# Cross-attention and a phase feed-forward on one core: the feed-forward products taken two halves at a time

## The chip, the cores and the metric

The kernel runs on 1 core of one Trainium2 chip. The metric is the time of one execution on the device, in microseconds (us). Before the change it is 1068.62 us, the median of 3 runs (1067.83 to 1068.67).

## The reference

For 4 batches of 2048 rows of 512 numbers, with a context of 128 rows of 384 numbers for each batch, all in float32:

```
x = x + attention(layernorm(x), ctx)     # 16 heads of 32, softmax over 128 context rows, then @ w_o + b_o
real = layernorm(x) @ cos(theta + theta_noise)
imag = layernorm(x) @ sin(phi + phi_noise)
x = x + sqrt(real * real + imag * imag)
```

## The kernel before, in words

The rows of x are cut into 32 tiles of 256 rows (T), each two halves of 128 rows (SUB = 2). A tile passes through a pipeline that is spread over several steps. In step `s`, which the function `step` writes out for each engine, tile s has its scores, exponentials and attended values; tile s+1 (`q_tile`) its queries and the row maxima of its scores; tile s+2 (`t1`) its first layer norm; tile s-1 (`x2_tile`) its output projection, residual and second layer norm; tile s-2 (`ffn`) its feed-forward products; tile s-3 (`done`) its square root, last addition and store. The steps run from -2 to 34; the order of the work on each engine is the order in which `step` writes it, engines wait for each other by counting semaphores, and every engine takes its instructions in that order.

Products with an accurate result are made of three passes: a number is split into a leading part and a remainder, and (leading, leading), (leading, remainder) and (remainder, leading) are accumulated. On TensorE, 4 blocks of 128 times 3 passes make 12 matmuls of 128x512 for one half of a tile. The feed-forward has four such groups for a tile: u = 0 and 1 are the two halves times the cosines, u = 2 and 3 the two halves times the sines. Results go to PSUM, which has 8 banks of 512 numbers a partition. The banks are shared by table:

```
VALUES_BANK = 2
Q_BANK = (0, 1)
WO_BANK = (0, 1)
FFN_BANK = (0, 1, 0, 1)
TR1_BANK = (2, 3)
TR2_BANK = (0, 1)
```

The attended values and their sums take banks 2 and 3, the scores and row maxima banks 4 to 7. In a middle step PE does: scores, first part (L989); output projection of both halves (L943, `wo`); values, first part (L1000); scores, second part; queries (L943, `wq`); values, second part; maximum scores, first half (L1019); 24 cosine products (L943, `wcos`); maximum scores, second half; 12 sine products; transposes of the row maxima (L1052); 12 sine products.

ScalarE (ACT) squares each of the four results out of its bank (`square`, L532). The two cosine squares have a place for each half in `sq_real`; the sine squares share one buffer, `sq_imag`, so the square u = 3 waits until VectorE (DVE) has added the square u = 2 to its cosine square (`add_squares`, L710). ACT then takes the root of both halves (L583), between two loads of function tables, and GpSimd (POOL) adds it to x (L463).

The layer-normed rows must be transposed. For most tiles this goes by way of memory: DVE transposes blocks of 32x32 (`transpose_blocks`, L727), SyncE (SP) issues 16 transfers that put the blocks in place (`move_blocks`, L350), ACT copies out the leading parts (`moved_hi`, L551) and DVE makes the remainders (`moved_lo`, L733). The first layer norm of tiles from 5 on and the second of tiles 2 to 30 go this way, the others by transposes on PE (L1036, `transposed_hi` L546, `transposed_lo` L721). SP also issues the store of the finished tile (L358) and, after this has landed, the load of a new one (L312).

Of the kernel before, what the change touches and what calls it, by code (L numbers as in the profile page):

```python
# [23 lines left out]
P = 128  # L24
# [8 lines left out]
SUB = T // P  # L33
# [25 lines left out]
FFN_BANK = (0, 1, 0, 1)  # L59
# [80 lines left out]
def xattn_ffn(nc, x, ctx_768, w_q, b_q, w_k, b_k, w_v, b_v, w_o, b_o, theta, phi, theta_noise, phi_noise, out):  # L140
    with ExitStack() as stack:
# [331 lines left out]
        def _(act):  # L473
# [35 lines left out]
            def step(s):  # L509
# [53 lines left out]
                if done.exists and not is_step(done, NT - 1):  # L563
                    square(done, 3)
# [16 lines left out]
                if done.exists and not is_step(done, NT - 1):  # L581
                    wait(act, sum_ready, done, SUB, SUB)
                    act.activation(sq_real[:, done.parity], sq_real[:, done.parity], ACT.Sqrt).then_inc(root_ready, SUB)  # L583
                    if s.exists:

                        act.preload_act_table_set(EXP_LN_SET)
# [27 lines left out]
                if ffn.exists:  # L614
                    square(ffn, 2)
                if is_step(ffn, NT - 1):
                    last_roots(0)
                    square(ffn, 3)
                    last_roots(1)
# [15 lines left out]
        def _(dve):  # L635
# [36 lines left out]
            def step(s):  # L672
# [208 lines left out]
                if done.exists and not is_step(done, NT - 1):  # L881
                    add_squares(done, 1)
# [41 lines left out]
                if ffn.exists:  # L924
                    add_squares(ffn, 0)
                if is_step(ffn, NT - 1):
                    last_result(0)
                    add_squares(ffn, 1)
                    last_result(1)
# [8 lines left out]
        def _(pe):  # L938
# [30 lines left out]
            def step(s):  # L969
# [55 lines left out]
                def feed_forward(tile, u, k_tiles=range(FT)):  # L1025
                    w, weights = u % SUB, wcos if u < SUB else wsin
                    last = product3(bank[:, FFN_BANK[u], :], lambda a, f: xt2[:, tile.parity, a, f, P * w:P * (w + 1)],
                                    lambda b, f: weights[:, b, f], k_tiles)
                    if FT - 1 in k_tiles:
                        last.then_inc(ffn_mm, 1)  # L1030
# [32 lines left out]
                def first_feed_forwards():  # L1063
# [9 lines left out]
                    feed_forward(ffn, 0)  # L1073
# [4 lines left out]
                    feed_forward(ffn, 1)  # L1078
# [25 lines left out]
                if x2_tile.exists:  # L1104
                    if is_step(x2_tile, 0):
                        pe.wait_ge(wlo_ready, 2)
                    wait(pe, att_ready, x2_tile, HALVES, HALVES)
                    wait(pe, sq_done, done, 2 * SUB, 3)
                    output_projection(0)
                    if is_step(s, 1) or is_step(s, 2):  # L1110
                        row_transposes(q_tile)
                    wait(pe, sq_done, done, 2 * SUB, 4)
                    output_projection(1)
                if s.exists:
                    if is_step(s, 0):
                        pe.wait_ge(v_ready, NB)
                    wait(pe, att_done, s, HALVES, 0)
                    if not rows1_moved(q_tile):
                        wait(pe, xt1_ready, q_tile, 2, 2)
# [26 lines left out]
                if ffn.exists:  # L1146
                    if is_step(ffn, 0):
                        pe.wait_ge(trig_lo, ANGLE_TILES)
                    wait(pe, sq_done, ffn, 2 * SUB, 1)
                    if not rows2_moved(x2_tile):  # L1150
                        wait(pe, xt2_ready, x2_tile, 2, 1)
                    feed_forward(ffn, 2)
# [3 lines left out]
                if t1.exists and not rows1_moved(t1) and not is_step(s, 0) and not is_step(s, 1):  # L1156
                    wait(pe, att_done, s, HALVES, HALVES)
                    row_transposes(t1)
# [3 lines left out]
                if q_tile.exists:  # L1162
                    maxima_transposes()
                if ffn.exists:
                    wait(pe, sq_done, ffn, 2 * SUB, 2)
                    if not rows2_moved(x2_tile):
                        wait(pe, xt2_ready, x2_tile, 2, 2)
                    feed_forward(ffn, 3)
# [27 lines left out]
```

## Time and profile before

| | |
|---|---|
| median of 3 runs | 1068.62 us |
| the profiled execution | 1067.56 us, of which the span from its first to its last instruction is 1065.6 us |
| PE busy | 1028.2 us, 96% of the span, 9148 matmuls |
| DVE busy | 823.0 us, 77% |
| ACT busy | 547.9 us, 51% |
| POOL busy | 295.9 us, 28% |
| chain of work that ended last | PE 90%, DVE 4%, all else under 2% each |
| L943, cosines and sines | 768 matmuls each, 189.3 and 193.9 us |

A busy PE is a PE that has a matmul in hand; since matmuls overlap, the mean duration of one (402 ns for 128x512) is longer than the distance between two starts. "PEld" is the loading of the stationary operand. The granted clock is a share of 2.4 GHz: 1.00 is that level, 0.50 is 1.2 GHz, and a value between comes from a stretch that has both.

### The profile page before, as it was taken

To read this page: it belongs to the slowest core of one execution; us is meant where nothing else is said; L and a number is where in the kernel's file an instruction comes from. 1 tells how busy PE (TensorE), PEld (TensorE's weight loads), DVE (VectorE), ACT (ScalarE), POOL (GpSimd) and SP (SyncE) were. 2 spreads that over 40 slices of the span, in tenths; PEclk is the share of its full clock that TensorE was granted. 3 is DMA by queue.
4 is the path that set the end of the run, shared out by engine and by line. 5 is a ranking of instruction groups with operands and counts; after the bars stand their busy time and mean duration, and the time that the engine had idled before them with its cause. 6 is when DMAs were issued, how large, how long until landed. Compare 5 with 4: busy or idle time off the path is not lost.

```text
span 1065.6 us, 22916 instructions
## 1 busy us (share of the span) xinstructions
PE 1028.2 (96%) x9148; PEld 799.8 (75%) x9148; DVE 823.0 (77%) x1259; ACT 547.9 (51%) x873; POOL 295.9 (28%) x303
## 2 busy tenths in 40 slices
PE   7877899999999999999999999999999999999997
PEld 4556688777777777877778777777777877778765
DVE  5999778787887788788778777887788788777552
ACT  4643555544555554445555544555554445555432
POOL 5564223211233332123333211233332123331110
PEclk9988999999999999999999999999999999999999
DMA  9200012222222122222221222222122222221111
GB/s 341 69 16 21 21 41 56 74 72 79 78 73 63 48 73 73 75 81 73 68 61 55 74 72 81 76 74 63 48 74 73 76 81 73 69 59 41 32 48 40
DMA packets 58554, 73.62 MB, mean 69 GB/s; under 512 B 16848, under 2 KB 46032, under 8 KB 58448
## 3 DMA queue, kind: packets, MB, share of 16 engines
q1 hardware_dynamic: 58448, 72.16, 22.1%
q8 instruction: 72, 1.18, 0.4%
q14 instruction: 34, 0.28, 0.1%
HBM read 25.96 MB, written 16.78 MB: 40 GB/s over the span
## 4 chain that ended last, share of the span: by engine, by line
PE 90%; DVE 4%; issue 1%; POOL 1%; SPq 1%; DMA 1%; ACT 1%; POOLq 0%; ACTq 0%; DVEq 0%
PE bank L943 68%; PE bank L1000 11%; PE bank L989 7%; PE bank L1019 3%; SPq L350 1%; DVE rowmax L704 1%; DVE xn L677 1%; DMA xres<-n_L_ffn_theta_noise_dram 1%; PE bank L1052 1%; PE bank L1036 1%; PE bank L958 0%; POOL sq_real L411 0%; DVE xres L646 0%; DVE probs L646 0%; DVE xt L721 0%
## 5 line engine op out<-in xcount | busy, mean ns | idle before, releaser
L943 PE MATMUL bank<-wsin,xt 128*128 128x512 f32 x768 | 193.9, 402 | 0.5 <-DVE xt L721 0.5
L943 PE MATMUL bank<-wcos,xt 128*128 128x512 f32 x768 | 189.3, 402 | 3.1 <-DVE xres L697 2.4
L943 PE MATMUL bank<-wo,att_t 128*128 128x512 f32 x768 | 190.9, 404 | 0.7 <-DVE att_t L766 0.7
L943 PE MATMUL bank<-xt,wq 128*128 128x256 f32 x1536 | 190.9, 283 | 0.0
L423 POOL TENSOR_TENSOR vareps<-meanvar,eps 128x2 f32<-128x2 f32 x64 | 20.8, 325 | 608.4 <-DVE meanvar L685 608.4
L943 PEld LDWEIGHTS bank<-xt,wq 128*128 128x128 f32 x1536 | 184.2, 188 | 4.8 <-issue 0.5
L943 PEld LDWEIGHTS bank<-wo,att_t 128*128 128x128 f32 x768 | 143.7, 191 | 37.8 <-issue 0.9
L943 PEld LDWEIGHTS bank<-wcos,xt 128*128 128x128 f32 x768 | 142.8, 189 | 38.7 <-issue 2.8
L943 PEld LDWEIGHTS bank<-wsin,xt 128*128 128x128 f32 x768 | 139.5, 188 | 32.7 <-issue 1.1
L704 DVE TENSOR_REDUCE rowmax<-bank 128x16 f32<-128x2048 f32 x64 | 145.5, 2274 | 16.1 <-PE bank L1019 16.1
L516 ACT ACTIVATE probs<-bank 128x512 f32<-128x512 f32 x256 | 131.5, 600 | 21.6 <-PE bank L989 21.6
L430 POOL TENSOR_TENSOR xres<-xres,bo_row 128x512 f32<-128x512 f32 x64 | 108.7, 1721 | 30.6 <-DVE xn L677 30.6
L532 ACT ACTIVATE sq_real<-bank 128x512 f32<-128x512 f32 x64 | 38.3, 598 | 143.8 <-PE bank L943 143.8
L532 ACT ACTIVATE sq_imag<-bank 128x512 f32<-128x512 f32 x64 | 38.4, 600 | 134.7 <-PE bank L943 134.7
L463 POOL TENSOR_TENSOR xres<-xres,sq_real 128x512 f32<-128x512 f32 x62 | 78.3, 1284 | 89.2 <-ACT sq_real L583 89.2
L559 ACT ACTIVATE qt<-bank,bq_col 128x256 fp32r<-128x256 f32 x128 | 53.8, 471 | 93.9 <-PE bank L943 93.9
L677 DVE TENSOR_SCALAR xn<-xres,meanvar,rstd 128x512 f32<-128x512 f32 x128 | 72.2, 585 | 33.7 <-POOL rstd L425 33.5
L733 DVE TENSOR_TENSOR xt<-xn,xt 128x1024 fp32r<-128x1024 f32 x56 | 67.5, 1205 | 25.4 <-ACT xt L551 25.4
L710 DVE TENSOR_TENSOR sq_real<-sq_real,sq_imag 128x512 f32<-128x512 f32 x64 | 43.4, 678 | 56.0 <-ACT sq_imag L532 56.0
L742 DVE SCALAR_TENSOR_TENSOR qt<-bank,bq_col,qt 128x256 fp32r<-128x256 f32 x128 | 55.6, 477 | 40.2 <-ACT qt L559 40.2
L1000 PE MATMUL bank<-probs,v_sb 128*32 128x256 f32 x1024 | 81.8, 391 | 2.3 <-ACT probs L516 2.3
L1000 PE MATMUL bank<-probs,ones 128*32 128x256 f32 x1024 | 80.2, 385 | 0.0
(121 smaller groups left out, 1272.4 us busy)
## 6 DMA issues: line engine op xcount, KB each, us to landing
xn<-angles SPq DMA_DIRECT2D x896, 32.0 KB, 1.8
xres<-in_x_dram SPq DMA_DIRECT2D x32, 512.0 KB, 3.6
out_dram<-xres SPq DMA_DIRECT2D x31, 512.0 KB, 2.9
probs<-in_L_xattn_w_q_dram SPq DMA_DIRECT2D x1, 1024.0 KB, 9.2
probs<-in_ctx_dram SPq DMA_DIRECT2D x1, 768.0 KB, 4.4
v_sb<-in_L_xattn_w_k_dram SPq DMA_DIRECT2D x1, 768.0 KB, 6.2
xres<-in_L_ffn_theta_dram SPq DMA_DIRECT2D x2, 256.0 KB, 7.6
xres<-n_L_ffn_theta_noise_dram SPq DMA_DIRECT2D x2, 256.0 KB, 7.7
```

Of the source, the lines that this page charges most:

```text
L430: last = pool.tensor_tensor(xres[:, tile.slot, w], xres[:, tile.slot, w], bo_row[:], ALU.add)
L463: pool.tensor_tensor(xres[:, done.slot, w], xres[:, done.slot, w], sq_real[:, done.parity, w], ALU.add).then_inc(result_ready, 1)
L516: act.activation(probs[:, h, j].rearrange("p i t -> p (i t)"), bank[:, HEAD_BANK + j], ACT.Exp, scale=SCALE).then_inc(exp_done, 1)
L532: act.activation(sq_real[:, tile.parity, u] if u < SUB else sq_imag[:], bank[:, FFN_BANK[u], :], ACT.Square).then_inc(sq_done, 1)
L559: last = act.activation(qt[:, 0, g], bank[:, Q_BANK[k], T * i:T * (i + 1)], ACT.Identity, bias=bq_col[:, g:g + 1])
L677: last = dve.tensor_scalar(xn[:, part, w], xres[:, tile.slot, w], meanvar[:, r, 0:1], rstd[:, r:r + 1], ALU.subtract, ALU.mult)
L704: dve.tensor_reduce(rowmax[:, w].rearrange("p (j e) -> p j e", j=HG)[:, :, 0:NG], bank[:, HEAD_BANK:HEAD_BANK + HG].rearrange("p j (g k) - ...
L733: dve.tensor_tensor(xt[:, 1].rearrange("p f (w i a) -> p (f w) i a", w=SUB, a=BLOCK), moved[part].rearrange("p (i g a) -> p g i a", i=BLOC ...
L742: last = dve.scalar_tensor_tensor(qt[:, 1, g], bank[:, Q_BANK[k], T * i:T * (i + 1)], bq_col[:, g:g + 1], qt[:, 0, g].bitcast(F32), ALU.ad ...
L943: last = pe.matmul(out_, left(a, f), right(b, f), start=(f == 0 and n == 0), stop=(f == FT - 1 and n == 2))
L989: last = pe.matmul(bank[:, HEAD_BANK + j, T * i:T * (i + 1)], left, right, start=(n == 0), stop=(n == 3), tile_position=(HD * j, 0))
L1000: last = pe.matmul(bank[HD * j:HD * (j + 1), VALUES_BANK + i, T * part:T * (part + 1)], ones[:] if part else v_sb[:, s.batch, HD * n:HD * ...
```

## The change

Both halves of a tile now go through the cosines together: `feed_forward_pair` gives each block and pass of the weights to half 0 and then to half 1, into banks 0 and 1 in turn, so that the two results are ready one matmul apart. Then both halves go through the sines in the same manner, into banks 2 and 3, those of the attended values, in two parts of 12 matmuls with the transposes of the row maxima between them. So PE waits ahead of the sines until DVE has read the attended values (`att_done`), no longer until the cosines' squares are done, and ahead of the next step's first values until both sine squares are done. ACT's square u = 2 moves from the end of its tile's step to the start of the next, where u = 3 was, and u = 3 moves behind the exponentials and the copy of the second rows; in the last tile's step both stay. DVE's first addition of squares moves to the next step too, directly in front of the second. In the first feed-forward step the transposes of the first rows and of the row maxima go ahead of all sines, and the sines wait until the first rows' remainders are made, since these transposes use banks 2 and 3 too.

```
-FFN_BANK = (0, 1, 0, 1)
+FFN_BANK = (0, 1, 2, 3)
...
                 if done.exists and not is_step(done, NT - 1):
-                    square(done, 3)
+                    square(done, 2)
...
                 if done.exists and not is_step(done, NT - 1):
+                    square(done, 3)
                     wait(act, sum_ready, done, SUB, SUB)
...
-                if ffn.exists:
+                if is_step(ffn, NT - 1):
                     square(ffn, 2)
-                if is_step(ffn, NT - 1):
                     last_roots(0)
...
                 if done.exists and not is_step(done, NT - 1):
+                    add_squares(done, 0)
                     add_squares(done, 1)
...
-                if ffn.exists:
+                if is_step(ffn, NT - 1):
                     add_squares(ffn, 0)
-                if is_step(ffn, NT - 1):
                     last_result(0)
...
+                def feed_forward_pair(tile, weights, banks, k_tiles):
+                    for f in k_tiles:
+                        for n, (a, b) in enumerate(((0, 0), (0, 1), (1, 0))):
+                            for w in range(SUB):
+                                last = pe.matmul(bank[:, banks[w], :], xt2[:, tile.parity, a, f, P * w:P * (w + 1)],
+                                                 weights[:, b, f], start=(f == 0 and n == 0), stop=(f == FT - 1 and n == 2))
+                                if f == FT - 1 and n == 2:
+                                    last.then_inc(ffn_mm, 1)
...
-                    feed_forward(ffn, 0)
                     if q_tile.exists:
                         wait(pe, q_ready, q_tile, 2, 2)
                         if not rows2_moved(x2_tile):
                             wait(pe, xt2_ready, x2_tile, 2, 2)
-                    feed_forward(ffn, 1)
+                    feed_forward_pair(ffn, wcos, FFN_BANK[0:2], range(FT))
...
-                    wait(pe, sq_done, done, 2 * SUB, 3)
+                    wait(pe, sq_done, done, 2 * SUB, 1)
                     output_projection(0)
...
-                    wait(pe, sq_done, done, 2 * SUB, 4)
+                    wait(pe, sq_done, done, 2 * SUB, 2)
                     output_projection(1)
...
                     wait(pe, att_done, s, HALVES, 0)
+                    wait(pe, sq_done, done, 2 * SUB, 2 * SUB)
...
-                    wait(pe, sq_done, ffn, 2 * SUB, 1)
-                    if not rows2_moved(x2_tile):
-                        wait(pe, xt2_ready, x2_tile, 2, 1)
-                    feed_forward(ffn, 2)
+                    wait(pe, att_done, s, HALVES, HALVES)
+                    if is_step(ffn, 0):
+                        row_transposes(t1)
+                        maxima_transposes()
+                        wait(pe, xt1_ready, t1, 2, 2)
+                    feed_forward_pair(ffn, wsin, FFN_BANK[2:4], range(0, 2))
...
-                if q_tile.exists:
+                if q_tile.exists and not is_step(ffn, 0):
                     maxima_transposes()
                 if ffn.exists:
-                    wait(pe, sq_done, ffn, 2 * SUB, 2)
-                    if not rows2_moved(x2_tile):
-                        wait(pe, xt2_ready, x2_tile, 2, 2)
-                    feed_forward(ffn, 3)
+                    feed_forward_pair(ffn, wsin, FFN_BANK[2:4], range(2, FT))
```

How the instructions then stand is shown at three places; the names in brackets are the semaphores for which an instruction waits. First ACT around the turn of a middle step, before. `sq_imag<-bank` is a sine square, `probs<-bank` an exponential, the two `xt<-xn` are the copies of the first rows (`rows1_in`) and of the second rows (`rows2_in`), `sq_real<-sq_real` the root.

```order
L532 ACTIVATE sq_imag<-bank 128x512 [waits sum_ready,ffn_mm]
L622 ACTIVATE negmax<-bank 128x256 [waits maxt_mm]
L551 ACTIVATE xt<-xn 128x1024 [waits rows1_in,q_mm]
L532 ACTIVATE sq_imag<-bank 128x512 [waits sum_ready,ffn_mm]
L516 ACTIVATE probs<-bank 128x512 [waits pv_mm,st_mm] x4
L551 ACTIVATE xt<-xn 128x1024 [waits rows2_in,ffn_mm]
L583 ACT_TABLE_LOAD [waits sum_ready]
```

And ACT at the same place now:

```order
L622 ACTIVATE negmax<-bank 128x256 [waits maxt_mm]
L551 ACTIVATE xt<-xn 128x1024 [waits rows1_in,q_mm]
L532 ACTIVATE sq_imag<-bank 128x512 [waits sum_ready,ffn_mm]
L516 ACTIVATE probs<-bank 128x512 [waits pv_mm,st_mm] x4
L551 ACTIVATE xt<-xn 128x1024 [waits rows2_in,ffn_mm]
L532 ACTIVATE sq_imag<-bank 128x512 [waits sum_ready,ffn_mm]
L584 ACT_TABLE_LOAD [waits sum_ready]
```

One sine square has left the place ahead of the negated maxima, and one now stands behind the copy that waits for `rows2_in`.

Second, DVE at the start of a middle step, before: layer-norm statistics, the addition of squares, the normalisation, the block transposes, the remainders of the second rows, and the residual.

```order
L685 BN_AGGR meanvar<-stats 128x2
L710 TENSOR_TENSOR sq_real<-sq_real,sq_imag 128x512 [waits sq_done]
L677 TENSOR_SCALAR xn<-xres,meanvar,rstd 128x512 [waits xt1_ready,rstd1_ready]
L677 TENSOR_SCALAR xn<-xres,meanvar,rstd 128x512
L727 STREAM_TRANSPOSE angles<-xn 128x4x4x32 [waits xn1_ready,rows1_in]
L727 STREAM_TRANSPOSE angles<-xn 128x4x4x32
L733 TENSOR_TENSOR xt<-xn,xt 128x1024 [waits xt2_hi]
L697 TENSOR_TENSOR xres<-bank,xres 128x512 [waits wo_mm,xb_ready]
```

And DVE there now:

```order
L685 BN_AGGR meanvar<-stats 128x2
L710 TENSOR_TENSOR sq_real<-sq_real,sq_imag 128x512 [waits sq_done] x2
L677 TENSOR_SCALAR xn<-xres,meanvar,rstd 128x512 [waits xt1_ready,rstd1_ready]
L677 TENSOR_SCALAR xn<-xres,meanvar,rstd 128x512
L727 STREAM_TRANSPOSE angles<-xn 128x4x4x32 [waits xn1_ready,rows1_in]
L727 STREAM_TRANSPOSE angles<-xn 128x4x4x32
L733 TENSOR_TENSOR xt<-xn,xt 128x1024 [waits xt2_hi]
L697 TENSOR_TENSOR xres<-bank,xres 128x512 [waits wo_mm,xb_ready]
```

Both additions now stand here; the first one came from the end of the step before, behind the row maxima.

Third, PE in the first feed-forward step (s = 2), before, from the cosines on; `bank<-ident,xn` are the transposes of the first rows, `bank<-ident,rowmax` those of the row maxima, and the other 12 sine products follow.

```order
L943 MATMUL bank<-wcos,xt 128x512 [waits xt2_ready,q_ready,x2_ready,trig_lo]
L943 MATMUL bank<-wcos,xt 128x512 x11
L943 MATMUL bank<-wcos,xt 128x512 [waits xt2_ready,q_ready]
L943 MATMUL bank<-wcos,xt 128x512 x11
L1019 MATMUL bank<-kt,qt 128x128 [waits max_ready]
L1019 MATMUL bank<-kt,qt 128x128 x15
L943 MATMUL bank<-wsin,xt 128x512 [waits xt2_ready,sq_done,trig_lo]
L943 MATMUL bank<-wsin,xt 128x512 x11
L1036 MATMUL bank<-ident,xn 128x128 [waits xn1_ready,att_done]
L1036 MATMUL bank<-ident,xn 128x128 x7
L1052 MATMUL bank<-ident,rowmax 128x128 [waits max_ready]
L1052 MATMUL bank<-ident,rowmax 128x128
```

And PE there now:

```order
L1029 MATMUL bank<-wcos,xt 128x512 [waits xt2_ready,q_ready,x2_ready,trig_lo]
L1029 MATMUL bank<-wcos,xt 128x512 x23
L1019 MATMUL bank<-kt,qt 128x128 [waits max_ready]
L1019 MATMUL bank<-kt,qt 128x128 x15
L1038 MATMUL bank<-ident,xn 128x128 [waits xn1_ready,att_done,trig_lo]
L1038 MATMUL bank<-ident,xn 128x128 x7
L1054 MATMUL bank<-ident,rowmax 128x128 [waits max_ready]
L1054 MATMUL bank<-ident,rowmax 128x128
L1029 MATMUL bank<-wsin,xt 128x512 [waits xt1_ready]
L1029 MATMUL bank<-wsin,xt 128x512 x23
```

The cosines have one wait in place of two, for both remainders of the queries and of the second rows, and both kinds of transposes stand ahead of 24 sine products in one piece, which wait for `xt1_ready`.

## Rows read from the trace of the kernel before

**Rows 1.** Stretches: length; busy us of PE, PEld, DVE, ACT, POOL; granted clock.
```profile
125.66:970.73 845.07, 845.07 (x7726) 664.73 (x7718) 674.06 (x1036) 445.36 (x710) 217.87 (x216) 1.00 0.23 68
```

**Rows 2.** Timeline, PE, a middle step: start, us, engine, line, operation, shape, count.
```profile
509.53 0.63 PE L989 MATMUL bank<-qt,kt 32*128 32x256 f32 x12
...
527.87 5.87 PE L943 MATMUL bank<-wcos,xt 128*128 128x512 f32 x24
...
540.27 0.63 PE L989 MATMUL bank<-qt,kt 32*128 32x256 f32 x12
```

**Rows 3.** Timeline, PE: two of the cosine products of that step, six apart.
```profile
529.84 0.40 PE L943 MATMUL bank<-wcos,xt 128*128 128x512 f32 x1
...
531.24 0.40 PE L943 MATMUL bank<-wcos,xt 128*128 128x512 f32 x1
```

**Rows 4.** Timeline, ACT in that step: exponentials, copy of the second rows.
```profile
510.81 2.07 ACT L516 ACTIVATE probs<-bank 128x512 f32<-128x512 f32 x4 [0.57 <-PE bank L989]
512.73 1.08 ACT L551 ACTIVATE xt<-xn 128x1024 fp32r<-128x1024 f32 x1
```

**Rows 5.** Timeline, DVE in that step; in brackets idle before and what ended it.
```profile
511.15 0.66 DVE L710 TENSOR_TENSOR sq_real<-sq_real,sq_imag 128x512 f32<-128x512 f32 x1
512.67 1.01 DVE L677 TENSOR_SCALAR xn<-xres,meanvar,rstd 128x512 f32<-128x512 f32 x2 [0.86 <-POOL rstd L425]
513.78 1.30 DVE L727 STREAM_TRANSPOSE angles<-xn 128x512 f32<-128x512 f32 x2
...
520.79 0.55 DVE L677 TENSOR_SCALAR xn<-xres,meanvar,rstd 128x512 f32<-128x512 f32 x1 [0.33 <-POOL rstd L425]
...
524.10 0.87 DVE L742 SCALAR_TENSOR_TENSOR qt<-bank,bq_col,qt 128x256 fp32r<-128x256 f32 x2
```

**Rows 6.** Timeline, POOL in that step: bias, later the second deviation.
```profile
513.76 3.59 POOL L430 TENSOR_TENSOR xres<-xres,bo_row 128x512 f32<-128x512 f32 x2 [1.12 <-DVE xn L677]
...
520.06 0.70 POOL L425 TENSOR_TENSOR rstd<-vareps,minus_half 128x2 f32<-128x2 f32 x1
```

**Rows 7.** SP's waits from 160 to 958 us: total us, times, longest us.
```profile
SPq L350 <- DVE angles L727: 158.2, 26, 7.1
SPq L312 <- DMA out_dram<-xres: 63.3, 25, 4.2
```

**Rows 8.** The page's DMA issues: count, size, median us from issue to landing.
```profile
xn<-angles SPq DMA_DIRECT2D x896, 32.0 KB, 1.8
```

**Rows 9.** Timeline, PE in step 2 (first feed-forward) and the start of 3.
```profile
127.39 5.84 PE L943 MATMUL bank<-wcos,xt 128*128 128x512 f32 x24
133.16 0.67 PE L1019 MATMUL bank<-kt,qt 32*128 32x128 f32 x16
...
137.53 0.38 PE L1052 MATMUL bank<-ident,rowmax 128*128 128x128 f32 x2
...
140.64 0.62 PE L989 MATMUL bank<-qt,kt 32*128 32x256 f32 x12
```

**Rows 10.** Timeline, DVE in step 2.
```profile
128.30 0.69 DVE L721 TENSOR_TENSOR xt<-bank,xt 128x512 fp32r<-128x512 f32 x1 [3.43 <-ACT xt L546]
...
134.34 2.28 DVE L704 TENSOR_REDUCE rowmax<-bank 128x16 f32<-128x2048 f32 x1
...
138.86 1.29 DVE L721 TENSOR_TENSOR xt<-bank,xt 128x512 fp32r<-128x512 f32 x2 [0.67 <-ACT xt L546]
```

**Rows 11.** Timeline, PE: sines of step 31, cosines of 32 and 33.
```profile
1019.11 5.87 PE L943 MATMUL bank<-wsin,xt 128*128 128x512 f32 x24
...
1032.99 7.39 PE L943 MATMUL bank<-wcos,xt 128*128 128x512 f32 x24 [2.41 <-DVE xres L697]
...
1048.90 5.88 PE L943 MATMUL bank<-wcos,xt 128*128 128x512 f32 x24 [0.69 <-ACT sq_imag L532]
```

**Rows 12.** Timeline, DVE in step 31: the last reading of the attended values.
```profile
1021.99 0.69 DVE L758 SCALAR_TENSOR_TENSOR att<-bank,rden 128x512 f32<-128x512 f32 x1
```

**Rows 13.** Timeline, ACT at the end: the last square.
```profile
1060.41 0.60 ACT L532 ACTIVATE sq_imag<-bank 128x512 f32<-128x512 f32 x1 [0.81 <-PE bank L943]
```

More of the change, by code:

```diff
@@ L1023, in scores_for_max @@
                     last.then_inc(smax_mm, 1)
[L1025 to L1030, printed above, removed]
+                def feed_forward_pair(tile, weights, banks, k_tiles):
[6 more added lines that the diff above has]
+                                    last.then_inc(ffn_mm, 1)
                 def transposes(part, k, banks, done):
@@ L1155, in step @@
                     k_product(1)
-                if t1.exists and not rows1_moved(t1) and not is_step(s, 0) and not is_step(s, 1):
+                if t1.exists and not rows1_moved(t1) and not is_step(s, 0) and not is_step(s, 1) and not ffn.exists:
                     wait(pe, att_done, s, HALVES, HALVES)
```

## Prediction

> **What bounds the kernel now.** I read the profile from the bound inwards: the busy times of the long middle stretch, then one step of it engine by engine, then SP's own waits, and last the first and the last feed-forward steps, which differ from the rest. From 125.66 to 970.73 us TensorE (PE) is busy for 845.07 of 845.07 us, with a granted clock of 1.00, the 2.4 GHz level [rows 1]. In that stretch only cheaper PE work or a new PE wait can move the time. A step takes 30.74 us: its first scores start at 509.53, the next step's at 540.27 [rows 2]. So there are two questions: does a product get cheaper in pairs, and does PE, which waits for nothing now, wait for something afterwards?
>
> **The products themselves.** They stay 1,536 products of 128x512 with as many weight loads. New are that two banks take turns and that two neighbours read the same cosines or sines. Before, the bank changes once in a group of 24 cosines, behind the twelfth. Six starts across that change lie 531.24 - 529.84 = 1.40 us apart, 0.233 each [rows 3]; the whole group has about (5.87 - 0.40)/23 = 0.238 [rows 2, 3]. So a change of bank costs nothing there, and the first product in a bank, which adds to nothing, is not cheaper. Neighbours with one moving operand stand nowhere in this trace, so I bound them: the columns alone take 512/2.4 GHz = 0.213 us, and products that did not overlap at all would take the 0.40 us that one lasts [rows 3]. That is -31 to +256 us over 1,536. The nearest row is the group with its change of bank: I take 0.
> The Trainium skill, "TensorE: Matmul & The Clock Gate", section "Back-to-back issue gap", gives N/2.4 + 2.5 ns between full-clock matmuls, about 216 ns for 512 columns. This trace does not agree for the products as they stand, with 233 ns [rows 3]. If pairing brought them to the page's figure, 1,536 x 17 ns = 26 us would come off PE's own work, an estimate; the second rival is about such a gain.
>
> **What moves on ACT and DVE.** PE's waits for the cosine squares ahead of the sines go. They are worth nothing in the middle, where PE has no idle time [rows 1]. In exchange both sine halves end together at the step's end. The third square takes the place of the fourth at the next step's start; the fourth goes behind four exponentials and behind the copy of the second rows (L551), which waits for transfers. DVE's second addition of squares then stands ahead of nearly all of DVE's step, and DVE works in order. Queued behind it are the normalisation and block transposes of the first rows (SP waits for them), the residuals, the normalisation of the second rows and the query remainders (PE waits for these). In the times of the middle step:
> - ACT's copy ends at 512.73 + 1.08 = 513.81 [rows 4]. ACT starts its next instruction about 0.1 us before the last one ends (the copy started 0.15 before 510.81 + 2.07). The fourth square, 0.60 us [rows 13], ends at 514.3.
> - The addition starts 0.03 later; the normalisation starts about 0.6 behind it (an addition takes 0.66) at 514.92 instead of 512.67 [rows 5]. The shift is 2.25 us.
> - POOL takes the normalised rows' bias, then the last result, then the second deviation, from 513.76 to 520.06 + 0.70 = 520.76, without a pause [rows 6], and DVE uses it at 520.79 [rows 5]. Shifted: 523.04.
> - From there DVE does not wait until the first query remainders end at 524.10 + 0.87 = 524.97 [rows 5]; shifted, 527.22. The second pair of remainders takes another 0.8: 528.02.
> - The cosine products start at 527.87 [rows 2]. The second remainders used to be needed only by the second half, 2.8 us later; the pair needs both. PE starts at 528.05, 0.18 us late.
> Steps 4 to 29, 26 of them, move both kinds of rows: 26 x 0.18 = **4.7 us**. The bounds are 0, if the handovers overlap 0.2 us more than I allow, and 0.55 a step, if they take 0.4 more: 0 to 14 us. The residuals shift too, but stay ahead of the queries. DVE's end of step loses an addition and the wait in front of it, so the shift does not reach the next step that way.
>
> **SP's ring.** The transfer for which ACT's copy waits is now part of a ring through SP: blocks of the first rows, the store, its landing, a load, blocks of the second rows, landing, copy, square, addition, normalisation, transposes, and SP again. SP waits for DVE's transposes 158.2/26 = 6.08 us a step [rows 7], so its own part takes 24.66. The rest: landing 1.8 us from issue [rows 8], some 1.2 behind the end of the last issue; copy to square 0.97; square and handover 0.63; addition 0.6; normalisation and transposes 513.78 + 1.30 - 512.67 = 2.41 [rows 5]; 0.2 for the other handovers: 6.0. The ring takes 30.7 us against 30.74, or 30.92 with the new wait: on the average it just fits. But the wait for the store is 63.3/25 = 2.5 us in the mean and 4.2 at most [rows 7]; where the long one falls, over 1 us passes to PE. For a few such steps I take **1.5 us**, an estimate between 0 and 10.
>
> **The first feed-forward step (2).** The cosines wait for both remainders of the second transposes: they started at 127.39 [rows 9], and the second remainder ends at 128.30 + 0.69 = 128.99 [rows 10], 1.64 us later. The maximum scores behind them end at 133.8 [rows 9] + 1.64 = 135.5, the row maxima (2.28 us, before from 134.34 on [rows 10]) at 137.8. The transposes of the first rows and of the maxima now stand ahead of all sines, which wait for the first rows' remainders. From the maxima's transposes to the last remainder it took 138.86 + 1.29 - 137.53 = 2.62 us [rows 9, 10]. So the sines start at 140.4, and 24 products at 5.8 us [rows 2] end at 146.2, where step 3 began at 140.64 [rows 9]: **+5.6 us**; 3.5 if a part overlaps, 7.5 if the pause lowers the clock.
>
> **The last steps.** In step 31 the sines came at 1019.11 [rows 11], right behind the second values. Those fill the banks that the sines now want, until DVE has read them at 1021.99 + 0.69 = 1022.68 [rows 12]: 3.6 us. Of this a part is hidden, since PE waited 2.41 us ahead of the cosines at 1032.99 [rows 11]. Now the sines end at 1028.5, the output projection (5.8) at 1034.3, the residual 0.7 later: the cosines start at 1035.0, **+2.0 us**. The low clock that follows a pause (7.39 us for 24 cosines, not 5.87 [rows 11]) I take as paid once, as now. In step 33 the cosines wait for a fourth square, now one addition and one square later, less the 0.23 by which the first half ends sooner: 0.66 + 0.60 - 0.23 + 0.07 = **+1.1 us** on the 0.69 there [rows 11]. At the very end the first half's square, addition and root, which lay beside the last sines [rows 13], come behind them: 0.60 + 0.66 + 0.6 - 0.23 + 0.07 = **+1.7 us**.
>
> **Sum.** 4.7 + 1.5 + 5.6 + 2.0 + 1.1 + 1.7 = 16.6 us. The profiled execution took 1067.56 us (span 1065.6): 1084.2. The median of the runs shown lies 1.06 higher, 1068.62, so I forecast **1085 us**.
>
> **Rivals.** First, the ring or DVE's chain binds harder than I make it: SP at its slow end, with a store of 4.2 in each step, would make the ring 30.7 + 1.7 = 32.4, 26 x 1.7 = 44 us; half of that with the other terms gives 1069 + 22 + 10 = 1101. For it: the ring has nothing to spare. Against: most store waits are short. Chance 0.20. Second, on the other side, pairs are cheaper because neighbours share the moving operand. It decides only if SP's ring is shorter too, since at 30.7 us a ring holds the step whatever PE saves; then the ends alone still give 1069 + 10.4 - 1 = 1078, slower. If the ring also lost 0.65 us, as where SP's pause falls well below its mean of 6.08, the step would be 30.1: 1069 + 10.4 - 17 = 1062. Against: rows 3, and two changes at once. Chance 0.04. Third, DVE's chain arrives in time and only the ends and the ring remain: 1069 + 11.9 = 1081, or 1079 without the ring; chance 0.12. Fourth, pauses lower the clock step by step: 1.5 us [rows 11] x 26 = 39, 1124. Against: pauses of 0.2 us are far from the 2.41 that preceded the low clock. Chance 0.02. The Trainium skill, same page, section "A second HAM failure mode: psum-queue depth-cycling", tells of such a kernel, one that cycles through PSUM banks and lets PE pause between groups; the granted clock of 1.00 while banks change in every group [rows 1] does not bear it out here. Fifth, the start and end waits are hidden and nothing is seen: 1069, chance 0.02.
>
> **How the numbers follow.** The forecast itself has 0.62, with a range of 1078 to 1092 of its own. 1075 to 1100 takes in the third rival and most of the first and leaves out about 0.15. A measurement of this kernel tells about 0.2% from no change. Faster 0.05 (the second rival and a little for what I overlook), same 0.03, slower 0.92.
>
> **What would show it.** PE idle ahead of the cosines, about 0.2 us a step, released by DVE's query remainders (L742), and a step of 30.9; starts of neighbouring products still 0.233 apart; DVE's second addition waiting for the fourth square at the step's start; SP's wait for DVE below 6 us; step 3 starting near 146; a PE wait ahead of the sines of step 31. I am wrong if the starts come closer than 0.233, if PE waits for the residuals or the second rows instead, or if the step stays at 30.74.

## The result and the profile after

The changed kernel takes 1099.18 us, the median of 4 runs (1095.29 to 1102.03), against 1068.64 for the kernel before: a ratio of 1.0281, 95% interval 1.0255 to 1.0306. It is slower, as forecast, but by 30.5 us where 16.6 were worked out. The profiled execution is the shortest of the four (1095.29 us, span 1093.3), so the trace shows 27.7 us of the 30.5; the rest has no trace.

The page of the profile: PE's line, then the chain of work that ended last, by engine, and the beginning of it by line. Before, PE alone had 90% of that chain; now it runs through SP's issuing of the moves (L350), the store's landing, DVE and POOL.

```profile
PE 1033.3 (95%) x9148; PEld 805.5 (74%) x9148; DVE 814.8 (75%) x1259; ACT 544.7 (50%) x873; POOL 296.2 (27%) x303
...
PE 35%; SPq 23%; DVE 12%; issue 9%; DMA 8%; POOL 8%; ACT 5%; ACTq 0%; DVEq 0%; POOLq 0%
SPq L350 22%; PE bank L1029 21%; PE bank L943 6%; DMA out_dram<-xres 4%; POOL xres L430 4%; DVE xn L677 4%; DMA xn<-angles 3%; PE bank L989 3%; PE bank L1000 2%; POOL xres L463 2%; DVE qt L742 2%; ACT probs L516 2%; ACT sq_imag L532 1%; ACT xt L551 1%; PE bank L1019 1%
```

I cut the span at three starts on PE: the second part of the scores in step 2, and the first scores of steps 3 and 31. "Step 2" below runs from that second part to the start of step 3, "middle" is steps 3 to 30, "end" is from step 31 on. All are differences of starts in the traces; what lies ahead of the first cut differs by up to 3 us between profiles of kernels that are alike there.

```
kernel                        step 2   middle     end    median us
before                         28.58   860.83   64.13     1068.64
after                          36.86   875.94   68.65     1099.18
e1 square ahead of the copy    38.06   860.90   67.15     1083.41
e2 same, but as late           37.56   868.24   68.61     1088.98
e3 only sines in pairs         34.73   871.14   68.41     1090.32
e4 ends undone                 28.66   878.82   66.41     1087.87
e5 ends undone, square ahead   28.68   860.83   65.15     1069.49
e6 e1 with spare products      36.06   860.83   68.61     1081.32
e7 load issued by ACT          36.91   869.80   68.67     1090.62
```

So step 2 costs 8.3 us, the middle 15.1 and the end 4.5. Up to 1.5 us of what the figures for step 2 differ by are the granted clock: behind the same wait of 1.50 us the 24 cosine products took 5.85 us at 1.00 after the change and in e7, but 7.38 to 7.39 us at 0.77 in e1, e2 and e6.

In the middle PE no longer works throughout (the row of windows that answers to [rows 1]: 863.42 of 875.94 us busy), and three waits have come, all for DVE. Columns of the second view: who waited for whom, us in total, times, longest.

```profile
148.71:1024.65 875.94, 863.42 (x7897) 681.78 (x7896) 674.66 (x1050) 453.68 (x727) 220.52 (x218) 1.00 0.22 67
```

```profile
PE bank L1029 <- DVE qt L742: 5.9, 26, 0.2
PE bank L1000 <- DVE att L758: 3.7, 13, 0.4
PE bank L943 <- DVE xres L697: 2.7, 8, 0.7
```

The first is the wait of the forecast. Here it is in a middle step in which it is the only one, PE's, DVE's and ACT's timeline, in the place of [rows 2, 4, 5] (start, busy us, engine and line; idle time before it and who ended it):

```profile
491.81 0.63 PE L989 MATMUL bank<-qt,kt 32*128 32x256 f32 x12
...
510.47 5.84 PE L1029 MATMUL bank<-wcos,xt 128*128 128x512 f32 x24 [0.23 <-DVE qt L742]
...
522.86 0.63 PE L989 MATMUL bank<-qt,kt 32*128 32x256 f32 x12
```

```profile
495.01 1.08 ACT L551 ACTIVATE xt<-xn 128x1024 fp32r<-128x1024 f32 x1
495.96 0.62 ACT L532 ACTIVATE sq_imag<-bank 128x512 f32<-128x512 f32 x1
```

```profile
496.61 0.69 DVE L710 TENSOR_TENSOR sq_real<-sq_real,sq_imag 128x512 f32<-128x512 f32 x1 [2.79 <-ACT sq_imag L532]
497.22 1.00 DVE L677 TENSOR_SCALAR xn<-xres,meanvar,rstd 128x512 f32<-128x512 f32 x2
...
508.67 1.66 DVE L742 SCALAR_TENSOR_TENSOR qt<-bank,bq_col,qt 128x256 fp32r<-128x256 f32 x4
```

DVE stands still for 2.79 us until the fourth square has come from behind the copy; the query remainders at the other end of its chain end at 510.33, and PE starts the cosines at 510.47. A step with this wait alone takes 31.04 to 31.06 us, 0.30 more than 30.75; over 26 steps that is 7.8 us. The other 7.3 of the 15.1 stand in steps that are longer still: 13 of the 26 take 31.28 us or more, the longest 32.11. That one, and SP in the step before it:

```profile
635.35 0.58 SPq L358 DMA_DIRECT2D out_dram<-xres  x1
640.39 0.34 SPq L312 DMA_DIRECT2D xres<-in_x_dram  x1
```

```profile
652.16 1.06 ACT L551 ACTIVATE xt<-xn 128x1024 fp32r<-128x1024 f32 x1 [0.96 <-DMA xn<-angles]
```

```profile
647.86 0.63 PE L989 MATMUL bank<-qt,kt 32*128 32x256 f32 x12
...
658.60 5.94 PE L943 MATMUL bank<-xt,wq 128*128 128x256 f32 x48 [0.71 <-DVE xres L697]
664.82 0.64 PE L1000 MATMUL bank<-probs,v_sb 128*32 128x256 f32 x8 [0.28 <-DVE att L758]
...
667.58 5.84 PE L1029 MATMUL bank<-wcos,xt 128*128 128x512 f32 x24 [0.23 <-DVE qt L742]
...
679.96 0.63 PE L989 MATMUL bank<-qt,kt 32*128 32x256 f32 x12
```

From the end of the store's issue to the load SP waits 640.39 - 635.35 - 0.58 = 4.46 us. The moves of the second rows behind it land later, ACT waits 0.96 for them, the copy comes 4.30 us into the step instead of 3.20, and PE waits 0.71 for residuals and 0.28 for attended values besides.

A store's wait is not the only thing that makes a step long. Of the 13, five follow a store wait of 3.4 to 4.5 us on SP (most are 2.3), six a landing of the second rows 2.3 to 2.9 us behind the last issue (most are 1.2), and two a step in which SP took 22.0 us to issue its 32 moves (21.5 or less in the others). Three store waits of 2.9 to 3.2 us are followed by no long step.

### The profile page after: what moved, and what is told of

Read it like the earlier page. It is cut to its first block, busy times and chain, and to the rows that moved or that the text cites. A ratio compares the mean times of both kernels' runs of the same rounds, so it can differ in the third digit from the quotient of the medians.

```text
span 1093.3 us, 22937 instructions
## 1 busy us (share of the span) xinstructions
PE 1033.3 (95%) x9148; PEld 805.5 (74%) x9148; DVE 814.8 (75%) x1259; ACT 544.7 (50%) x873; POOL 296.2 (27%) x303
## 3 DMA queue, kind: packets, MB, share of 16 engines
q1 hardware_dynamic: 58448, 72.16, 21.5%
## 4 chain that ended last, share of the span: by engine, by line
PE 35%; SPq 23%; DVE 12%; issue 9%; DMA 8%; POOL 8%; ACT 5%; ACTq 0%; DVEq 0%; POOLq 0%
SPq L350 22%; PE bank L1029 21%; PE bank L943 6%; DMA out_dram<-xres 4%; POOL xres L430 4%; DVE xn L677 4%; DMA xn<-angles 3%; PE bank L989 3%; PE bank L1000 2%; POOL xres L463 2%; DVE qt L742 2%; ACT probs L516 2%; ACT sq_imag L532 1%; ACT xt L551 1%; PE bank L1019 1%
## 5 line engine op out<-in xcount | busy, mean ns | idle before, releaser
L1029 PE MATMUL bank<-wsin,xt 128*128 128x512 f32 x768 | 197.8, 409 | 5.8 <-DVE att L758 3.6
L1029 PE MATMUL bank<-wcos,xt 128*128 128x512 f32 x768 | 187.1, 399 | 10.1 <-DVE qt L742 5.9
L1029 PEld LDWEIGHTS bank<-wsin,xt 128*128 128x128 f32 x768 | 142.8, 192 | 39.2 <-DVE att L758 4.0
L532 ACT ACTIVATE sq_real<-bank 128x512 f32<-128x512 f32 x64 | 34.7, 595 | 163.2 <-PE bank L1029 163.2
L989 PEld LDWEIGHTS bank<-qt,kt 32*128 32x128 f32 x1536 | 56.0, 188 | 26.1 <-issue 24.3
L727 DVE STREAM_TRANSPOSE angles<-xn 128x512 f32<-128x512 f32 x112 | 72.8, 688 | 2.8
```

The source lines that it names most:

```text
L727: last = dve.transpose(stage[part].rearrange("p (j f w a) -> p f j w a", j=BLOCKS, f=FT, w=SUB)[:, :, :, w], xn[:, part, w].rearrange("p ( ...
L989: last = pe.matmul(bank[:, HEAD_BANK + j, T * i:T * (i + 1)], left, right, start=(n == 0), stop=(n == 3), tile_position=(HD * j, 0))
L1029: last = pe.matmul(bank[:, banks[w], :], xt2[:, tile.parity, a, f, P * w:P * (w + 1)], weights[:, b, f], start=(f == 0 and n == 0), stop=( ...
```

## The experiments

**First, where the middle goes.** Theory: a chain from ACT's copy of the second rows through the fourth square to DVE, closed into a ring by SP. Rival: the pairs themselves, or the later sine squares.

e1 puts the fourth square ahead of the copy:

```
                     for k in range(HG):
                         exps(k)
+                if done.exists and not is_step(done, NT - 1):
+                    square(done, 3)
                 if rows2_moved(ffn):
                     ...
-                    square(done, 3)          # behind the copy
```

> Pairs as in the change, but ACT's fourth square stands ahead of the copy of the second rows, not behind it, so that it waits for no transfer. Theory (ring and late remainders): of the 27.7 us that the profiled execution of the changed kernel is slower, 15.1 lie in the middle steps, both parts because the fourth square stands behind that copy; DVE's chain comes about 0.95 us earlier than in the changed kernel and the ring through SP is cut, so every middle step is 30.75 us again, PE has no idle ahead of the cosines, the start (+8.1) and the end (+4.5) stay: about 1080 to 1081 us, and repeated runs agree within 2 us. Rival A (DVE's chain alone, no ring): the same. Rival B (the alternating products or their banks cost time themselves): 1094 to 1100 us with steps of 31.0 and more.

Measured 1083.41 us (1.0135, 1.0121 to 1.0149). Windows of e1, same columns as [rows 1]:

```profile
160.00:985.00 825.00, 825.00 (x7594) 649.34 (x7587) 654.15 (x1016) 433.08 (x696) 215.10 (x213) 1.00 0.24 70
```

PE has no idle time and the middle takes 860.90, against 860.83 before: the whole loss of the middle hangs on where this one square stands. What is left of e1's loss is step 2 (+9.5 us) and the end (+3.0); the rest lies ahead of the first cut. The time is 2.4 us over the upper figure expected, and none of that is in the middle: in this trace the cosines of step 2 have the low clock too, and the stretch ahead of the first cut is 2.7 us longer than before.

e2 keeps the square ahead of the copy but delays it by two idle copies, so that the square is as late as after the change (4.16 us into a step, 4.15 after) and no longer waits for a transfer:

```
+                        act.activation(spare[:], spare_in[:], ACT.Copy)            # 512 wide
+                        act.activation(spare[:, 0:192], spare_in[:, 0:192], ACT.Copy)
                     square(done, 3)
```

> As the run before, but with two idle copies on ACT of about 0.95 us together ahead of the fourth square in the steps that move both kinds of rows, so that it comes as late as in the changed kernel, while it waits for no transfer. Theory: only the late query remainders are left, every middle step 30.98 to 31.1 us alike, about 1086 to 1089 us, repeated runs within 2 us. Rival A (no ring): as slow as the changed kernel, 1094 to 1100 us, since the fourth square is as late. Rival B: 1094 to 1100 us as well.

Measured 1088.98 us (1.0192, 1.0177 to 1.0208). PE's waits in e2:

```profile
PE bank L1037 <- DVE qt L750: 6.0, 26, 0.2
```

The wait for the query remainders is all there is; every step takes 31.01 to 31.03 us, none is longer, though long store waits (8 of over 2.6 us, the longest 4.3) and late landings (up to 3.2 us behind the last issue) stand in this trace too. Lateness alone costs 7.4 us in the middle; the uneven steps need the path through the transfers, and the rivals, for whom e2 would have stayed with the changed kernel, fall.

e3 is the other way about: the changed kernel with its cosines again one half after the other, so that the second remainders are not needed early.

```
-                    feed_forward_pair(ffn, wcos, FFN_BANK[0:2], range(FT))
+                    feed_forward(ffn, 1)     # and feed_forward(ffn, 0) ahead of the wait for the second query remainders
```

> The cosines as before the change, one half after the other, the second half alone waiting for the second query remainders; the sines in pairs and all else as in the change. Theory: the constant wait of 0.23 to 0.29 us ahead of the cosines goes, but the ring still binds, in more steps than now since the step itself is shorter; middle steps of 30.75 to 32 us, uneven, mean 31.0 to 31.2; 1 to 5 us less than the changed kernel, 1089 to 1096 us, repeated runs several us apart. Rival A (DVE's chain, no ring): about 15 us less, 1080 to 1083 us. Rival B: half the middle loss, about 7 us less, from the cosines no longer alternating.

Measured 1090.32 us (1.0201, 1.0183 to 1.0218). PE's waits in e3:

```profile
PE bank L943 <- DVE xres L697: 4.5, 7, 1.0
PE bank L1000 <- DVE att L758: 3.8, 14, 0.4
```

The wait for the query remainders is gone, and the steps are as uneven as after the change (up to 32.17; the middle is 10.3 us over the kernel before). So either loss stands without the other; but the two alone, 7.4 in e2 and 10.3 here, are more than the 15.1 of both together, so they overlap.

e5 has the square ahead of the copy and pairs only for tiles 1 to 28; the first and the last three tiles run as before the change:

```
+LAST_PAIRED = NT - 4
+def paired(t):
+    return 1 <= t.c <= LAST_PAIRED
```

> Pairs only for tiles 1 to 28, the fourth square ahead of the copy of the second rows; tile 0 and tiles 29 to 31 go through the feed-forward as before the change. Theory: nothing of the loss is left and a pair is neither cheaper nor dearer than two groups: 1067.5 to 1069.5 us, the same as the kernel before. Rival B (products in pairs cost time): 1075 us or more. If neighbours with one moving operand were cheaper: 1066 us or less.

Measured 1069.49 us, the median of 11 runs, against 1068.63 for 15 of the kernel before: 1.0006 (0.9997 to 1.0015). With PE busy throughout,

```profile
160.00:985.00 825.00, 825.00 (x7545) 649.19 (x7546) 652.96 (x1012) 436.47 (x699) 214.21 (x212) 1.00 0.23 69
```

a step of pairs takes 30.75 us, as one without. Products in pairs are neither cheaper nor dearer.

**Then the ends.** e4 takes only the ends out of the changed kernel; the square stays behind the copy (its diff is that of e5 without the moved square).

> The changed kernel, with tile 0 and tiles 29 to 31 taken out of the pairs: their products run one half after the other, as before the change, and only tiles 1 to 28 are paired, with the fourth square still behind the copy of the second rows. Theory: start and end costs (8.1 us at the start and 4.5 at the end in the profile after, 12.6 together) go, and the steps in the middle stay as uneven as they are, between 31.04 and 32.1 us with a mean near 31.3 and up to 31.5: 1083 to 1088 us. Rival: the late start sets the ring through SP off badly for the rest of the run, and without it the ring settles, so that every middle step is near 31.04: 26 x 0.29 = 7.6 us above the kernel before, 1075 to 1078. Second rival: the middle is held by the ring whatever the ends do, and time saved at the start is only waited off later: 1092 or more.

Measured 1087.87 us (1.017, 1.0152 to 1.0189). Step 2 is back at 28.66. The end is not quite: 2.3 us of its 4.5 stay, since PE now waits 3.75 us for the residual ahead of the cosines of step 32 (2.41 before [rows 11]) and these then take 8.34 us (7.39). The middle stays uneven, with 878.82 us and steps up to 32.43, so neither rival holds: the uneven steps do not come from the late start, and what the start saves is not waited off. In the profile the ring even costs 10.2 us here (878.82 - 860.83 - 7.8).

e6 asks why the sines of step 2 take so long. It adds to e1 spare products in PE's pauses:

```
+                        wait(pe, sq_done, ffn, 2 * SUB, 1)
+                        spare_products(5)     # ahead of the maxima's transposes
                         maxima_transposes()
+                        spare_products(9)     # ahead of the sines
```

> The kernel with the fourth square ahead of the copy of the second rows, and 14 spare products of 128x512 added in the first feed-forward step (2): 5 behind the cosines, where TensorE waited for the scores' maxima, and 9 ahead of the sines, where it waited for the first rows' remainders; their bank is overwritten by the next scores. Theory: the sines of that step took 7.7 to 8.3 us instead of 5.9 because the pauses ahead of them had lowered the granted clock; with TensorE kept at work there the clock stays at the 2.4 GHz level, the 24 sines take about 5.9 us, and the time is 2 to 4 us under the kernel with the square first (1083.4): 1079 to 1081.5. Rival: the sines are slow for where they write, the banks of the attended values, or for their operands, which have only just been written: still about 8 us with a full clock, and 1083 to 1085 us.

Measured 1081.32 us (1.0113, 1.0096 to 1.0129); the interval overlaps that of e1 a little, so the time alone does not settle it. The rows do, with one trace of each kernel. PE's timeline and the windows (the figure behind POOL's is the granted clock), first both of e1, then both of e6:

```profile
145.21 7.72 PE L1030 MATMUL bank<-wsin,xt 128*128 128x512 f32 x24 [2.29 <-DVE xt L722]
```

```profile
145.20:152.85 7.65, 7.64 (x24) 5.82 (x24) 1.39 (x4) 0.12 (x1) 0.89 (x2) 0.73 0.00 0
```

```profile
144.46 5.87 PE L1030 MATMUL bank<-wsin,xt 128*128 128x512 f32 x24 [0.17 <-DVE xt L722]
```

```profile
140.12:150.26 10.14, 9.76 (x45) 7.06 (x43) 4.29 (x7) 1.50 (x4) 0.89 (x2) 1.00 0.00 0
```

Same operands, same banks, same 24 products, and the same cosines ahead of them (7.38 us in both): 7.72 us behind a pause at a clock of 0.73, 5.87 without the pause at 1.00. It is the clock, not where the sines write. More work for PE made step 2 shorter, 36.06 us instead of 38.06.

**Last, is the store's wait in the ring?** e7 is the changed kernel with the load issued by ACT, so that SP goes from the store straight on to the second rows; the fourth square stays where the change put it.

```
-                if load.c > 3 and load.exists:
+                if load.c > 3 and load.exists and not act_loads(load):     # on SP
                     load_x(load)
...
+                if load.exists and act_loads(load):                        # on ACT
+                    act.wait_ge(out_stored[load.slot], 16 * (load.c // NX))
+                    act.dma_start(xres[:, load.slot], x_tiles[load.batch, load.chunk]).then_inc(x_loaded[load.slot], 16)
```

> The changed kernel, with the load of each later tile's input (from tile 8 on) issued by ACT, ahead of the squares of the cosines, instead of by SP between the store and the moves of the second rows. The load still waits for the store, but SP does not wait for it any more, so the wait for the store (70.1 us over 26 steps in the profile after, 2.7 a step and up to 4.4) drops out of the ring through SP, while the fourth square stays behind the copy of the second rows. Theory: the uneven steps come from this ring, which the store's wait fills up; with it out the steps from 9 on are all near 31.04 us, TensorE keeps its wait of 0.2 for the second query remainders in each, the waits for the residuals and the attended values go, and 7 to 11 us come off: 1088 to 1092 us, about where the kernel with the square cut loose from the copy stands (1089). Rival: not the store but the late landings of the rows' moves make steps long, whatever else stands in the ring: still steps of 31.6 and more where a landing takes over 2 us, and 1095 to 1100. Second rival: ACT itself is now held up by the store's wait ahead of the cosines' squares, and the sines' start slips: over 1100.

Measured 1090.62 us (1.0208, 1.0191 to 1.0225), 8.6 under the changed kernel. SP's waits and PE's in e7:

```profile
SPq L316 <- DMA out_dram<-xres: 4.6, 2, 2.3
```

```profile
PE bank L1037 <- DVE qt L750: 5.9, 26, 0.2
PE bank L951 <- DVE xres L705: 0.3, 1, 0.3
PE bank L1008 <- DVE att L766: 0.3, 1, 0.3
```

Every step since the load left SP takes 31.04 to 31.11 us; the one of 31.70 follows right behind the last load on SP. Landings of over 2.2 us behind the last issue still come, six of them, two of these of second rows (2.5 and 2.7 us), and no step is longer for them: with 2.3 us or more of store wait out of it, the ring has room for a late landing, and the first rival falls. ACT's wait holds nothing up: behind the load it still waits 5.15 us for PE before the squares of the cosines, so the second falls too. e2 cuts the ring at the square, e7 at the store, and either takes the uneven steps away: the ring is shown, and the store's wait in it.

## Why the prediction was right in its sign, and where it missed

- **The products: 0, right.** Pairs leave a group of 24 at 5.84 us (5.87 before), and e5 puts the whole kernel at 1.0006 of the one before (0.9997 to 1.0015). The Trainium skill ("TensorE: Matmul & The Clock Gate", "Back-to-back issue gap") gives the 216 ns that the prediction cites as the gap of an isolated matmul, and about 131 ns for a sustained stream of weight loads and matmuls of 512 columns. This trace agrees with neither, in pairs or before: (5.84 - 0.40)/23 = 0.237 us.
- **The late query remainders: mechanism right, size low.** 0.18 a step was worked out; PE's wait is 0.23 and the step 0.30 longer, 7.8 us instead of 4.7. The path was the one named, and DVE's part of it came as forecast: the normalisation starts 497.22 - 491.81 = 5.41 us into the step, against 512.67 - 509.53 = 3.14 before [rows 2, 5], a shift of 2.27 (2.25 forecast), and the remainders end 18.52 us into it (18.49). Too low was the last handover: PE starts 0.14 us behind the remainders, where 0.03 was allowed.
- **SP's ring: the step that failed.** The text put the ring at 30.7 to 30.9 us, "on the average it just fits", and took 1.5 us "for a few such steps". It measured 7.3 in the profile, 8.6 as the difference of medians to e7, 10.2 to e2. The mechanism was right and inside the bounds of 0 to 10, or at their edge; the mis-sized term is the number of late steps, half of the 26 and not a few. The sum worked with the store's mean wait of 2.5 and the usual landing of 1.2 behind the last issue, for a ring without slack, and then looked for long store waits alone. Those stand ahead of five of the 13 long steps; late landings and slow issuing, which the sum held at their usual sizes, stand ahead of the other eight. And no short piece wins anything back: none of steps 4 to 29 is under 31.04.
- **Range and rival: luck in both.** 1099.18 is outside the forecast's own 1078 to 1092 and only 0.8 us inside the stated 1075 to 1100, with single runs up to 1102.03. It is 2 us from the first rival's figure (1101), and that rival had the mechanism; but its 22 us for the ring are two to three times what was measured, and step 2 and the remainders made up the rest. Of the 11.1 us by which the trace is over the sum, the ring has 5.8, the remainders 3.1 and step 2 2.5; the end is 0.3 under. I gave the rival 0.20; a ring that "just fits" deserved more. The chances of the forecast and the five rivals add up to 1.02.
- **Step 2: path right, clock left out.** The cosines came 1.51 us later (1.64 forecast), the transposes of the maxima at 137.75 (137.8), the sines at 140.47 (140.4). Then PE's timeline and the windows after:

```profile
128.90 5.85 PE L1029 MATMUL bank<-wcos,xt 128*128 128x512 f32 x24 [1.50 <-DVE xt L721]
...
137.75 0.44 PE L1054 MATMUL bank<-ident,rowmax 128*128 128x128 f32 x2 [1.38 <-DVE rowmax L704]
140.47 8.32 PE L1029 MATMUL bank<-wsin,xt 128*128 128x512 f32 x24 [2.29 <-DVE xt L721]
148.71 0.63 PE L989 MATMUL bank<-qt,kt 32*128 32x256 f32 x12
```

```profile
139.06:145.90 6.84, 5.43 (x13) 4.28 (x14) 2.73 (x6) 0.52 (x2) 0.89 (x2) 0.50 0.00 0
```

The clock is 0.50, the 1.2 GHz level, for 6.84 us, and the sines take 8.32 instead of 5.87: +8.1 at the start of step 3 (8.3 from the first cut on), where 5.6 was taken and "7.5 if the pause lowers the clock" was named. I had the price and chose the case without it, though [rows 11] show a low clock behind a pause of 2.41 us; here three pauses make 5.2.

- **The last steps: path right, sizes near.** PE's timeline after, in the place of [rows 11]:

```profile
1045.91 7.42 PE L1029 MATMUL bank<-wsin,xt 128*128 128x512 f32 x24 [3.56 <-DVE att L758]
...
1059.77 5.84 PE L1029 MATMUL bank<-wcos,xt 128*128 128x512 f32 x24 [0.83 <-issue]
...
1074.86 5.87 PE L1029 MATMUL bank<-wcos,xt 128*128 128x512 f32 x24 [1.88 <-ACT sq_imag L532]
```

The sines of step 31 wait 3.56 (3.6 forecast), and now they take the low clock (7.42) that the cosines of step 32 had: paid once, as said, only elsewhere. With these 1.55 us put aside the parts, counted from the start of step 31, are +2.05 to the cosines of step 32 (2.0), +0.73 to those of step 33 (1.1) and +1.74 behind them (1.7); 4.5 together, 4.8 forecast.

- **The other rivals** did not come about. Pairs were not cheaper. Pauses of 0.2 to 0.7 us did not lower the clock: 1.00 over the whole middle, with PE waiting in nearly every step, once to three times in 31 us. The Trainium skill (same page, "A second HAM failure mode: psum-queue depth-cycling") tells of a kernel whose clock fell for frequent short pauses between groups; the pauses of this middle did not do that.
- **The signs.** One was wrong: SP's wait for DVE did not fall below 6 us; without the one short wait of 0.3 us for second rows in step 29 it rose to 172.6/26 = 6.64, because the steps became longer. A ring that binds shows at its lowest pauses, not in their mean: in steps 4 to 29 none of these 26 is under 5.95 us, and seven stand at 5.95 or 5.96, in the very steps that follow a long store wait or slow issuing. That is the 6.0 that the prediction added up for the ring's other part; before the change the pauses went down to 5.03. PE's waits for the residuals, named as a sign of being wrong if they came instead, came besides, in 8 steps.

SP's waits after, in the place of [rows 7]:

```profile
SPq L350 <- DVE angles L727: 172.9, 27, 7.8
SPq L312 <- DMA out_dram<-xres: 70.1, 26, 4.4
```

What stays open: 3.9 us between the profiled execution and the median of the changed kernel, which no trace shows. Two parts vary between traces: the ring (7.3 here, 10.2 in e4) and the clock at the start and end (1.5 us in step 2 alone). The record has a mean granted clock of 0.984 for the profiled execution and 0.979 to 0.980 for the other three, so the clock is likely to have a share; how much each has was not measured.

## What to carry to other kernels

When an edit closes a loop of waits, size it by the slow end of each of its pieces and not by their means: in a loop without slack a long store wait, a late landing or slow issuing each made steps longer here, and nothing gave time back. Before grouping products, look at what stands behind the later consumers on their in-order engines: here one 0.6 us square behind a copy that waits for a transfer cost 15 us, and moving it ahead gave these back. At starts and ends, count the clock behind the new pauses as a term of its own.

## What the runs showed of the hardware that I had not expected

Long landings and long store waits come with instruction fetches. The transfers between 634 and 641 us of the trace after, around the store that took 5.0 us to land, and those between 666 and 672, around the next one, with 2.9:

```profile
q8 instruction: 1, 0.02, 1.6%
...
out_dram<-xres SPq DMA_DIRECT2D x1, 512.0 KB, 5.0
```

```profile
q8 instruction: 1, 0.02, 0.9%
...
out_dram<-xres SPq DMA_DIRECT2D x1, 512.0 KB, 2.9
```

Queue 8 carries 72 packets of 16 KB in the run, about two a step. In the trace after, all 8 store waits of over 2.6 us have such a packet between the store's issue and the load's, or just ahead of it, and 5 of the 18 short ones do, the second one above among them. All 13 moves of rows that land over 1.6 us behind their last issue have one within 1.2 us of that issue, and 3 of the 43 others. In the trace before it is 5 of 5 and 5 of 5, in that of e2 8 of 8 and 11 of 12. This is a coincidence in traces; no run here moved the fetches, so that they cause the delay is not shown.
